# Routing in five batches inside the attention's loop, in place of a routing stage of its own

## What was changed

`route` goes; its work enters the loop of `attend`. After units 5, 11, 17, 22 and 24 the tiles since the batch before (12, 12, 12, 10 and 4) are routed: `shifted` and ScalarE's Exp two iterations later, `chosen`, `counted` (on TensorE) and `placed` in the iteration after that, with a running base of counts per expert carried from batch to batch. Pool then issues the scatters of a placed batch, at most six in an iteration. The counts go to a part of the PSUM bank that holds the logits, so the next transposes wait until they are read. The loops of TensorE and VectorE get one iteration more.

```diff
@@ -1047,7 +1047,16 @@
...
+ROUTED = (5, 11, 17, 22, NU - 1)
...
@@ -1093,6 +1102,18 @@
...
+        C0 = 2 * E_N
+
+        def batch(u, lag):
+            if u - lag not in ROUTED:
+                return None
+            b = ROUTED.index(u - lag)
+            return b, 2 * (ROUTED[b - 1] + 1 if b else 0), 2 * ROUTED[b] + 2
...
+                g.iota(w8[:, :, :], pattern=[[0, NT], [-1, E_N]], base=E_N, channel_multiplier=0, allow_small_or_imprecise_dtypes=True).then_inc(s_rc, 1)
+                g.memset(z50[:, :], 0.0).then_inc(s_rc, 1)
+                g.memset(ones[:, :], 1.0).then_inc(s_rc, 1)
+                g.memset(tri[:, :], 1.0).then_inc(s_rc, 1)
+                g.iota(tok[:, :], pattern=[[T, NT]], base=1, channel_multiplier=1, allow_small_or_imprecise_dtypes=True).then_inc(s_rc, 1)
                 g.wait_ge(s_w, LOADS)
                 g.sem_inc(s_go, 1)
-                for u in range(NU):
-                    g.wait_ge(s_x[u % 4], 32 * (u // 4) + 32)
-                    g.sem_inc(s_go, 1)
-                    g.tensor_tensor(xs[u % 4][:, :, :], xs[u % 4][:, :, :], bp[:, :].unsqueeze(1).to_broadcast([T, 2, C]), ALU.add).then_inc(s_xb, 1)
+                scattered = 0
+                for u in range(NU + 4):
+                    if u < NU:
+                        g.wait_ge(s_x[u % 4], 32 * (u // 4) + 32)
+                        g.sem_inc(s_go, 1)
+                        g.tensor_tensor(xs[u % 4][:, :, :], xs[u % 4][:, :, :], bp[:, :].unsqueeze(1).to_broadcast([T, 2, C]), ALU.add).then_inc(s_xb, 1)
+                    if u == 0:
+                        g.wait_ge(s_rc, 5)
+                        g.sem_inc(s_go, 1)
+                        g.affine_select(out=tri[:, :], in_=tri[:, :], compare_op=ALU.is_ge, fill=0.0, base=0, pattern=[[1, T]], channel_multiplier=-1).then_inc(s_rc, 1)
+                        g.tensor_copy(xn2[:, :, C], tok[:, :]).then_inc(s_rc, 1)
+                        g.wait_ge(s_rc, 7)
+                        g.sem_inc(s_go, 1)
+                    known = [b for b in range(len(ROUTED)) if ROUTED[b] + 4 <= u]
+                    if known:
+                        g.wait_ge(v_di, known[-1] + 1)
+                        g.sem_inc(s_go, 1)
+                        for t in range(scattered, min(2 * ROUTED[known[-1]] + 2, scattered + (6 if u < NU + 3 else NT))):
+                            g.indirect_dma_start(out=buf_dram, out_offset=bass.IndirectOffsetOnAxis(ap=dst_i[:, t:t + 1], axis=0),
+                                                 in_=xn2[:, t, :], in_offset=None, bounds_check=E_N * ROOM - 1, oob_is_err=False).then_inc(s_sc2, 16)
+                            scattered = t + 1
+                assert scattered == NT
+                g.wait_ge(s_sc2, 16 * NT)
...
+                    if batch(u + 1, 3):
+                        pe.wait_ge(v_cn, batch(u + 1, 3)[0] + 1)
...
+                def counted(u):
+                    if not batch(u, 3):
+                        return
+                    b, t0, t1 = batch(u, 3)
+                    n = (t1 - t0) * E_N
+                    if u - 2 < NU:
+                        pe.wait_ge(a_xt, u - 1)
+                    else:
+                        pe.wait_ge(v_l, NU)
+                    pe.wait_ge(s_rc, 7)
+                    pe.wait_ge(v_oh, b + 1)
+                    chosen = oh[:, t0:t1, :].rearrange("p t e -> p (t e)")
+                    pe.matmul(p_g[0:T, C0:C0 + n], tri[:, :], chosen, start=True, stop=True)
+                    pe.matmul(p_g[0:T, C0 + n:C0 + 2 * n], ones[:, :], chosen, start=True, stop=True).then_inc(p_cn, 1)
 
                 pe.wait_ge(s_c, 8)
...
                 y0_of(0)
-                for u in range(NU + 2):
+                for u in range(NU + 3):
                     if u < NU:
...
                         turned(u - 2)
                     if u + 1 < NU:
                         n2_of(u + 1)
                     if u < NU:
                         sums_of(u, 2)
                         y_grown(u, 1)
-                    if u >= 2:
+                    counted(u)
+                    if 0 <= u - 2 < NU:
                         gated(u - 2)
                     if u + 1 < NU:
...
                         sd_of(u - 1)
+                    if batch(u, 2):
+                        b, t0, t1 = batch(u, 2)
+                        a.wait_ge(v_e, b + 1)
+                        a.activation(lg[:, t0:t1, :], lg[:, t0:t1, :], ACT.Exp).then_inc(a_e, 1)
...
+
+                links = [0]
+
+                def link(ins):
+                    links[0] += 1
+                    ins.then_inc(v_r, 1)
+                    v.wait_ge(v_r, links[0])
+
+                def each(a, t0, t1):
+                    return a[:, t0:t1].unsqueeze(2).to_broadcast([T, t1 - t0, E_N])
+
+                def shifted(u):
+                    if not batch(u, 2):
+                        return
+                    b, t0, t1 = batch(u, 2)
+                    l = lg[:, t0:t1, :]
+                    v.wait_ge(v_l, ROUTED[b] + 1)
+                    link(v.tensor_reduce(m[:, t0:t1], l, AX.X, ALU.max))
+                    v.tensor_tensor(l, l, each(m, t0, t1), ALU.subtract).then_inc(v_e, 1)
+
+                def chosen(u):
+                    if not batch(u, 3):
+                        return
+                    b, t0, t1 = batch(u, 3)
+                    l, o1 = lg[:, t0:t1, :], oh[:, t0:t1, :]
+                    v.wait_ge(a_e, b + 1)
+                    link(v.tensor_reduce(m[:, t0:t1], l, AX.X, ALU.add))
+                    link(v.reciprocal(m[:, t0:t1], m[:, t0:t1]))
+                    link(v.tensor_tensor(l, l, each(m, t0, t1), ALU.mult))
+                    link(v.tensor_reduce(coef[:, t0:t1], l, AX.X, ALU.max))
+                    link(v.tensor_tensor(o1, l, each(coef, t0, t1), ALU.is_equal))
+                    v.wait_ge(s_rc, 7)
+                    link(v.tensor_tensor(l, o1, w8[:, t0:t1, :], ALU.mult))
+                    link(v.tensor_reduce(idx[:, t0:t1], l, AX.X, ALU.max))
+                    v.tensor_tensor(o1, l, each(idx, t0, t1), ALU.is_equal).then_inc(v_oh, 1)
+
+                def placed(u):
+                    if not batch(u, 3):
+                        return
+                    b, t0, t1 = batch(u, 3)
+                    n = (t1 - t0) * E_N
+                    at = slice(t0, t1)
+                    within = p_g[0:T, C0:C0 + n].rearrange("p (t e) -> p t e", e=E_N)
+                    tot = p_g[0:T, C0 + n:C0 + 2 * n].rearrange("p (t e) -> p t e", e=E_N)
+                    v.wait_ge(p_cn, b + 1)
+                    v.wait_ge(v_oh, b + 1)
+                    link(v.tensor_copy(tots[:, at, :], tot))
+                    if b:
+                        link(v.tensor_tensor(tots[:, t0, :], tots[:, t0, :], base[:, :], ALU.add))
+                    for e in range(E_N):
+                        last = v.tensor_tensor_scan(ex[:, at, e], tots[:, at, e], z50[:, at], 0.0, ALU.add, ALU.add)
+                    link(last)
+                    v.tensor_copy(base[:, :], ex[:, t1 - 1, :])
+                    link(v.tensor_tensor(tots[:, at, :], ex[:, at, :], tot, ALU.subtract))
+                    v.tensor_tensor(tots[:, at, :], tots[:, at, :], within, ALU.add).then_inc(v_cn, 1)
+                    v.wait_ge(v_cn, b + 1)
+                    link(v.tensor_tensor(tots[:, at, :], tots[:, at, :], oh[:, at, :], ALU.mult))
+                    link(v.tensor_reduce(pos[:, at], tots[:, at, :], AX.X, ALU.add))
+                    v.tensor_scalar(idx[:, at], idx[:, at], -float(ROOM), float(E_N * ROOM), ALU.mult, ALU.add)
+                    link(v.tensor_scalar(pos[:, at], pos[:, at], -1.0, None, ALU.add))
+                    link(v.tensor_scalar(kept[:, at], pos[:, at], float(CAP), None, ALU.is_lt))
+                    v.tensor_tensor(xn2[:, at, C + 1], coef[:, at], kept[:, at], ALU.mult)
+                    link(v.tensor_tensor(to[:, at], pos[:, at], idx[:, at], ALU.add))
+                    link(v.tensor_scalar(kept[:, at], kept[:, at], -float(NONE), float(NONE), ALU.mult, ALU.add))
+                    v.tensor_tensor(dst_i[:, at], to[:, at], kept[:, at], ALU.add).then_inc(v_di, 1)
 
                 v.wait_ge(s_c, 4)
...
                 lin_of(0)
                 w_of(0)
                 den_of(0)
-                for u in range(NU + 2):
+                for u in range(NU + 3):
                     if 1 <= u <= NU:
                         o_of(u - 1)
                     if u < NU:
                         rec_of(u)
-                    if u >= 2:
+                    if 0 <= u - 2 < NU:
                         xn_of(u - 2)
+                    chosen(u)
                     if u + 1 < NU:
                         n2_kept(u + 1)
                         lin_of(u + 1)
                     if 1 <= u <= NU:
                         x1_of(u - 1, 0)
-                    if u >= 2:
+                    if 0 <= u - 2 < NU:
                         logits_kept(u - 2)
+                    shifted(u)
```

(33 more changed lines are left out.)

## The program it belongs to

```python
logits = x @ gate_w + gate_b                 # x: the normalised rows, (6250, 256)
probs = softmax(logits); idx = argmax(probs)
prb = take_along_axis(probs, idx)
one_hot = jax.nn.one_hot(idx, E)             # E = 8
pos = (cumsum(one_hot, axis=0) * one_hot).sum(-1) - 1   # place of the token in its expert
kept = pos < C                               # C = ceil(1.25 * 6250 / 8) = 977
buf = zeros((E, C, D)).at[idx, pos_safe].set(x, mode='drop')
hmid = relu(einsum('ecd,edf->ecf', buf, w1) + b1)
ybuf = einsum('ecf,efd->ecd', hmid, w2) + b2
y = ybuf[idx, min(pos, C - 1)] * (prb * kept)
```

## The kernel as it stood

| what | us |
|---|---|
| median of 3 runs | 2378.77 |
| the profiled execution, its own time | 2379.04 |
| its span in the profile | 2377.3 |
| TensorE / VectorE / ScalarE / Pool busy in the span | 1990.8 / 1475.4 / 1118.3 / 741.5 |
| one iteration of the attention's loop (statistics at L1366 from 1655.11 to 1674.85) | 19.74 |
| eight gate matmuls (L1209) begun at 1764.00 / the next eight, begun at 1775.71 | 1.04 / 1.85 |
| the 50 scatters of Pool (L1531), busy | 59.6 |

### Its profile

How to read it: one execution, slowest core, us unless ns; L and a number is a source line. 1 busy time by engine, 2 the same in 40 slices (tenths; PEclk the granted TensorE clock), 3 DMA queues, 4 the chain that set the end, 5 groups by cost and what they waited for, 6 DMA issues and landing times. The chain is left out here.

```text
span 2377.3 us, 41289 instructions
## 1 busy us (share of the span) xinstructions
PE 1990.8 (84%) x13742; PEld 1325.6 (56%) x13742; DVE 1475.4 (62%) x3508; ACT 1118.3 (47%) x2931; POOL 741.5 (31%) x814
## 2 busy tenths in 40 slices
PE   1767888876199999999996999999991089999997
PEld 0223333322099999999993555555550056666665
DVE  5898888881389888888883555555542024444433
ACT  1545666667166666666663555555540022222221
POOL 1101111110266777767770000000003633322221
PEclk9889999988599999999998999999995589999999
DMA  2000000002210000000001111111101242222210
GB/s 84 27 20 23 27 29 29 27 18 96 107 75 0 0 0 0 0 0 0 0 0 44 50 54 53 53 53 53 53 27 42 65 146 90 76 84 89 98 44 7
DMA packets 69316, 103.89 MB, mean 44 GB/s; under 512 B 15559, under 2 KB 58252, under 8 KB 68438
## 3 DMA queue, kind: packets, MB, share of 16 engines
q1 hardware_dynamic: 48531, 71.97, 9.2%
q0 software_dynamic: 20672, 30.38, 4.5%
HBM read 57.48 MB, written 49.98 MB: 45 GB/s over the span
## 5 line engine op out<-in xcount | busy, mean ns | idle before, releaser
L994 ACT ACTIVATE st_F<-st_ps_s 125x512 f32<-125x512 f32 x400 | 206.5, 604 | 126.1 <-PE st_ps_s L932 126.1
L1285 ACT ACTIVATE at_F<-at_ps_s 128x500 f32<-128x500 f32 x400 | 202.7, 600 | 127.6 <-PE at_ps_s L1161 127.6
L1655 PE MATMUL ex_y<-ex_w,ex_hT 128*128 128x256 f32 (+1 forms) x1024 | 227.5, 380 | 0.0
L1645 PE MATMUL ex_h<-ex_XT,ex_w 128*128 128x465 f32 (+1 forms) x512 | 211.1, 573 | 1.8 <-DMA ex_w<-in_w 1.8
L1655 PEld LDWEIGHTS ex_y<-ex_w,ex_hT 128*128 128x128 f32 (+1 forms) x1024 | 187.5, 185 | 32.4 <-issue 3.2
L1731 DVE TENSOR_TENSOR ex_yo<-ex_y,ex_b 128x256 f32<-128x256 f32 x64 | 27.1, 424 | 265.5 <-PE ex_y L1655 264.6
L321 ACT ACTIVATE ST<-pss 128x128 f32<-128x128 f32 (+3 forms) x644 | 167.7, 260 | 5.2
L1678 ACT ACTIVATE ex_hT<-ex_h,ex_b 128x465 f32<-128x465 f32 (+1 forms) x128 | 85.5, 668 | 175.6 <-PE ex_h L1645 175.6
L201 PE MATMUL pq<-QP 128*128 128x128 f32 (+1 forms) x1104 | 167.5, 274 | 0.0
L1127 POOL TENSOR_TENSOR at_xs<-at_xs,aw_bp 125x512 f32<-125x512 f32 x25 | 31.9, 1275 | 427.6 <-DMA at_xs<-in_x 427.6
L1645 PEld LDWEIGHTS ex_h<-ex_XT,ex_w 128*128 128x128 f32 x512 | 97.2, 190 | 111.9 <-issue 107.8
(11 more groups left out here) (356 smaller groups left out, 4809.4 us busy)
## 6 DMA issues: line engine op xcount, KB each, us to landing
ex_w<-in_w SPq DMA_DIRECT2D x16, 1024.0 KB, 9.7
write_rows<-st_big SPq DMA_DIRECT2D x1, 7812.5 KB
ex_xr<-expert_rows SPq DMA_DIRECT2D x8, 903.0 KB
st_xs<-in_x POOLq DMA_DIRECT2D x50, 125.0 KB, 2.4
xT_tiles<-st_XK POOLq DMA_DIRECT2D x50, 125.0 KB, 2.4
at_xT<-xT_tiles SPq DMA_DIRECT2D x25, 250.0 KB
at_xs<-in_x SPq DMA_DIRECT2D x25, 250.0 KB
x_rows<-x SPq DMA_DIRECT2D x25, 250.0 KB
```

The source lines that it names most:

```text
L994: a.activation(F[g][h][0:T, :], S[h][0:T, :], ACT.Square).then_inc(a_sq, 1)
L1285: a.activation(F[n % 2][h][:, :, :].rearrange("p g t -> p (g t)"), S[h][:, 0:2 * TW], ACT.Square).then_inc(a_sq, 1)
L1645: last = pe.matmul(p_h[n % 2][:, 0:hi - lo], w1s[:, b, k, f * P:(f + 1) * P], XT[b][:, k, lo:hi], start=(k == 0), stop=(k == KC - 1))
L1655: last = pe.matmul(p_y[n % 2][0:m, 0:C], hT[:, f, j * P:j * P + m], w2s[:, b, f, :], start=(f == 0), stop=(f == FC - 1))
```

## Expected

The prediction took the 109 us routing chain between last logits and experts, mostly Pool's 50 scatters, to set the end. It summed 87 - 4 - 18 = 65 us gained, giving 2314 us, range 2298 to 2333 us.

## Timing with the edit

The kernel now needs 2.4% less time.

The changed kernel takes 2323.08 us, the median of 4 runs (2322.55 to 2325.25), against 2379.43 us (2377.99 to 2382.85, 4 runs) before: a ratio of 0.9764, 95% interval 0.9751 to 0.9776, 56 us less.

A forecast was written before the change was run, and what follows sets the result against it.

The forecast's parts named there:

- the forecast's main step: In the attention's loop: 36 scatters issue while TensorE is still busy with units, leaving 14 scatters, 22 us.
- The stretch behind the last logits: From the last logits to the experts' first issue: 22 us instead of 109, so 87 us gained.
- The barrier's end: Between Pool's last scatter and the experts' start: 5 us, as in the profile before.
- The delay of the last normalisation: At the last unit: placing batch four just ahead of its normalisation delays that by 4 us.
- The loop's cost: In the attention's loop: routing operations cost about 6 us for each of three batches, 18 us.
- the placing of a batch: On VectorE in the loop: some 23 operations, an estimated 3.7 us, push TensorE back by 2.5 us.
- the two table loads of ScalarE: On ScalarE in the loop: up to two table loads per batch cost up to 2.6 us.
- the counting matmuls: On TensorE in the loop: its counts cost another 1 us per batch.
- The way to slower: In the loop: stalls drop TensorE's clock for good, adding 260 us, ending near 2570 us; slower given 0.03.

## Looking back

### Why the prediction was right, and where it missed

The forecast was 2314 us in 2298 to 2333; measured were 2323.08 us, 56 us below before, where 65 had been summed.

**What makes the kernel faster** is that 36 of the 50 scatters, which Pool issues one after another at 1.5 us each, now issue while TensorE still works through the attention's loop. That was the forecast's main step, and it is shown: with the routing left in the loop and only the scatters moved behind it the kernel took 2385.5 us, 0.23% more than before. The stage that went, with its transition of 8.3 us and its chain of small operations, is worth no more than what its work costs in the loop and at the loop's end: in that kernel's profile the stretch from the last logits to the experts is 11.5 us shorter than before the change, and the last logits come 11.5 us later.

**The stretch behind the last logits** was forecast to shrink from 109 to 22 us; it is 31.8 us, and this is the step that was wrong in size, by 10 us. Two terms of it were too small. The barrier's end was taken from the old routing stage as 5 us, and it takes 11.5 us: the new last stage is the attention's, which clears 54 semaphores one by one where the routing stage cleared 9. With 30 semaphores more the stretch grew by 4.5 us, 0.149 us each. Their number did not change in all (45 + 9 before, 54 after); the 45 used to be cleared inside the 8.3 us that the forecast counted as removed, an estimated 6.7 us of it at that price. So the two old boundaries, 8.3 and 5.0 us, became one of 11.5, and only 1.8 us was gained there. And Pool ended 20.3 us behind the last logits instead of 17: the fourth batch's ten scatters began 3.8 us ahead of the logits instead of 5, and the 14 took 24.1 us instead of 22, since Pool pauses 3.7 us once (between 1813.5 and 1817.2 us), as it does in the kernel before.

**The delay of the last normalisation** by the fourth batch's placing, forecast at 4 us, is 3.4: from the last square root to the logits 7.96 us instead of 4.52.

**The loop's cost** was forecast at 18 us, all of it from routing operations, and is 14.1 us with other parts. The mechanism was right: the placing of a batch, some twenty small operations, takes 3.65 us on VectorE (3.7 was estimated), fills the 1.18 us that were free and makes TensorE wait for the transposed rows. The routing operations cost 9.0 us for three batches, 3 each, where 6 each were forecast. The placing costs 2.1 to 2.3 us (2.5 forecast); the two table loads of ScalarE (for Exp, and back), forecast at up to 2.6, cost TensorE a wait of 0.33 us, the rest of them lies in time that ScalarE had free; the counting matmuls cost 0.51 us, not 1. The term that was too large is above all that of the table loads. The other 5.0 us are the scatters, which the forecast put in the loop for nothing. With the scatters moved out, the iteration of the second placing and the next one went from 22.2 and 21.1 us to 22.0 and 19.74. The smaller part, 0.2 us, is VectorE's normalisation, on which TensorE waits: it takes 0.94 us beside a scatter and 0.73 with the scatters moved out. For the larger part, 1.3 us, the timeline of the changed kernel shows how: six scatters take Pool 9 us, so its next addition of a bias to the rows (1.27 us) comes late and falls on a product of VectorE with two operands in SBUF.

```profile
1611.23 2.09 DVE L1420 TENSOR_TENSOR at_o<-at_yv,at_rec 128x500 f32<-128x500 f32 x1
...
1611.50 1.27 POOL L1155 TENSOR_TENSOR at_xs<-at_xs,aw_bp 125x512 f32<-125x512 f32 x1
```

That product takes 2.09 us here, 2.07 behind the third placing and 0.68 in every other iteration. In the kernel with 30 semaphores more the iteration of the second placing was longer (23.8 us, the granted clock 0.83 from 1590 to 1600 us), and the addition was over before the product began (1611.80 and 1612.54 us): the product took 0.68 us and its iteration 19.73. The Trainium skill, "GPSIMD Engine Reference", section 1 (Specifications), says that GpSimd shares its SBUF interfaces with VectorE and contends with VectorE instructions that have two SBUF inputs or run in a 2-port mode; by that rule the product is one to suffer, and the trace agrees: 2.09 us against 0.68. Behind the first placing the addition missed the product, and the scatters' 2.0 us there are mostly TensorE's clock: after a wait of 2.09 us for the normalisation (1.76 with the scatters moved out) it went on at a granted clock of 0.79 (1472 to 1480 us), which is partly at the lower of its two levels, where the kernel with the scatters behind the loop had 1.00.

**The loop's entry** was not in the forecast. The profiled execution reaches the first statistics 4.3 us later than before, 2.4 of them because TensorE works there at the lower clock (6.67 us from the matmuls of line 1198, which wait for VectorE's product, to the unit's second sums, 4.30 before). Letting Pool make the routing's constants (step tables and masks) later, away from its first additions, did not bring it back (2324.55 us). It is not shown to be a steady cost of the change: the profile with the scatters behind the loop, whose entry holds the same instructions, has 4.30 us there, and the other three executions of the changed kernel, with spans 2.1 to 2.7 us shorter and a mean clock of 0.946 to 0.947 against 0.942, would fit an entry at the higher clock; no trace of them shows it.

Added up for the profiled executions: 77.3 us gained behind the last logits, less 3.1 at the loop's end (the 3.4 us, and 0.3 us that the last full iteration is shorter), 14.1 in the loop, 4.3 at its entry and 1.9 in the experts' stage (478.7 us against 476.8; 478.5 with the scatters behind the loop, so they are not its cause, which stays open): 53.9, and the spans differ by 53.8 us. The forecast's two errors, 10 us too much gain behind the logits and 4 us too much cost in the loop, partly cancelled, which was luck, and the entry and the experts took the rest.

**The way to slower**, a clock that falls at the first wait and stays down, did not come: over the loop (1305 to 1770 us) the mean granted clock is 1.00, and the one fall in it (0.79 from 1472 to 1480 us) was over within an iteration.

### What to carry to other kernels

A chain of indirect DMAs that one engine issues at a fixed pace is worth hiding under another engine's work as soon as its inputs can be had in parts; the small operations that make them available may cost about as much in the loop as they did apart. When a stage is merged into another, what the old boundary did goes with it: price the new end by the stage that now stands there, with all that it has to clear, and not by the row of the stage that went. And work that is put on an idle engine moves that engine's other work in time, so look for what the moved instructions will run beside.

### What the runs showed of the hardware

- Clearing a semaphore at a stage's end costs 0.149 us, in the path between two stages: 30 more made it 4.5 us longer. Pool's idle time there ends with its own queue (11.48 us, `POOLq`).
- An addition of Pool (125 x 512, 1.27 us) made a product of VectorE with two SBUF operands beside it take 2.09 us instead of 0.68 (1.47 us in another place).
- VectorE's normalisation of two tiles (125 x 256 each) took 0.94 us beside a scatter issued by Pool, and 0.73 with the scatters moved out of the loop.
- Pool pauses for 3.7 us between the 39th and the 40th of the 50 scatters, before the change, after it and with all scatters behind the loop (idle of 3.72, 3.74 and 3.75 us), whatever the pace at which the first 39 were issued. No run here tells why.
- After a wait of 1.74 us at the same place of the program TensorE went on at the lower clock in one kernel (0.66 over ten microseconds) and at the higher in another (1.00); the length of the last wait alone does not decide it.
